# Score products that ask only for the visible columns in the four narrowest key tiles

## The chip, the cores and the metric

The kernel runs on the 8 cores of one Trainium2 chip, one launch, the same program on every core. A run's time is the device time of the slowest core. Nothing is exchanged between the cores while it runs. The kernel before takes 291.68 us (median of 3 runs, 290.41 to 296.19).

## The reference, cut to what matters

One layer: attention with rotary positions and a causal mask on 2048 tokens of 512 features in 16 heads of 32, a layer norm of the sum with the input, then a gated feed-forward of width 2048 and a second layer norm. The part that the change touches is

```python
scores = jnp.einsum('bhqd,bhkd->bhqk', q, k) * scale
causal = jnp.triu(jnp.ones((t, t), dtype=bool), k=1)
scores = jnp.where(causal[None, None], -jnp.inf, scores)
probs = jax.nn.softmax(scores, axis=-1)
y = jnp.einsum('bhqk,bhkd->bhqd', probs, v)
```

## The kernel before

Core c owns every eighth token, c, c + 8 and so on: TQ = 256 queries. Each core makes keys and values for all 2048 tokens itself (the first 150 us, `project_program`), then runs `attention_and_ffn_program`: the attention from about 151 to 224 us, the output product and first norm up to about 234 us, then the feed-forward, which ends the run.

The attention is a list of NE = 64 steps e. There are G = 4 groups of HG = 4 heads, and in a group 16 key tiles j of 128 keys, taken in order. Since queries are dealt out by eights, key tile j hides the first 16 * j of the core's 256 queries: `width(j)` = 256 - 16 * j are visible, `seen(e)` is their slice. Tiles 12 to 15 of each group have 64, 48, 32 and 16 visible queries. A step passes four engines:

- TensorE (PE), `scores(e)`: one product for each of 4 heads (L1016), with 128 keys as the stationary operand and the 256 queries as the moving one (100 rows: the two parts of key and query, and 4 rows that carry the negated maxima), into one of S3 = 3 pairs of PSUM banks. Then two small products (L1021) add the mask of the 16 columns on the diagonal. Those columns of the bank that lie before `first` are written and never read.
- ScalarE (ACT), L1243: exp of the visible columns alone, into one of PR = 4 buffers `probs`.
- TensorE, `values(e)` (L1049): four heads, each with 32 columns of `v_all` as stationary operand, the visible columns of `probs` moving. The trace shows each such product as two.
- VectorE (DVE), `add(e)` (L1308, L1305 for a group's first tile): adds `probs` to the running sum `acc`.

Each engine has its list written out, so order is fixed. PE issues two `scores` ahead, then two `values`, and so on (LEAD = 2); behind a group's first pair it takes `sums` of the group before (L1059). `scores(e)` waits for exp of step e - 3. The exp of step e waits for `scores(e)`, and for `values` and `add` of step e - 4, whose buffer it takes. DVE also holds, between adds, reciprocals (L1324, L1336) and divisions for the group before, two rounds of weight scaling (L1313, L1315), and copies (L1406). After the last tile PE goes on to the output products (`out_products`, L1093 and L1099), part of which stand ahead of the last `sums` and do not wait for it. SyncE loads the next keys when the scores that use a slot are done.

Of the kernel before, what the change touches and what calls it, by code (L numbers as in the profile page):

```python
# [15 lines left out]
P = 128  # L16
T = 2048
TQ = T // CORES
# [8 lines left out]
TB = BLK // P  # L27
# [9 lines left out]
NROW = MROW + HG  # L37
# [4 lines left out]
def width(j):  # L42

    return TQ - STRIP * j


def at_least(eng, sem, value):

    if value > 0:
        eng.wait_ge(sem, value)  # L50
# [55 lines left out]
def slot_of(s):  # L106

    return FIRST_SLOTS.get(s, s % NS)
# [684 lines left out]


LAST = (G - 1) * NJ
CAST_AT = {LAST + 9: 0, LAST + 13: 1}
TAIL_AT = {2 * n + 2: EARLY + n for n in range(NS - EARLY)}

# [11 lines left out]
def attention_and_ffn_program(nc, out, parts, scales, s_down, w_ffn, x_own, v_all, tail_rows, mask, ident16, ones, mean_of,  # L810
# [8 lines left out]
    with ExitStack() as ctx:  # L819
# [35 lines left out]
        first, second = slice(0, P), slice(P, TQ)  # L855
# [62 lines left out]
        def seen_of(j):  # L918

            return slice(TQ - width(j), TQ)  # L920

        def seen(e):
            return seen_of(ORDER[e % NJ])

        with nc.Block() as block:
# [20 lines left out]
            def _(pool):  # L946
# [12 lines left out]
                def low(g):  # L959
                    pool.wait_ge(y_hi_done, g + 1)  # L960
                    nc.gpsimd.tensor_tensor(y_lo[:, g, :], y[:, g % 2, :], y_hi[:, g, :].bitcast(F32),
                                            ALU.subtract).then_inc(y_lo_done, 1)
# [13 lines left out]
                for e in range(NE):  # L976
# [4 lines left out]
                    g, i = divmod(e, NJ)  # L981
                    if g and i == (13 if e >= LAST else 15):
                        low(g - 1)
# [16 lines left out]
            def _(pe):  # L1000
                def scores(e):
                    g, i = divmod(e, NJ)
                    j = ORDER[i]
                    s = g * NB + BLOCKS.index(j // TB)
                    if e == 0:
                        pe.wait_ge(q_loaded, 16)
                    if i in FIRST_USE:
                        pe.wait_ge(k_loaded[slot_of(s)], 16 * (s // NS + 1))
                        if EARLY <= s < NS:

                            pe.wait_ge(tail_done, s - EARLY + 1)

                    at_least(pe, exp_done, e - S3 + 1)
                    banks = ps[:, 2 * (e % S3):2 * (e % S3) + 2, :].rearrange("p a (n q) -> p a n q", q=TQ)
                    for h in range(HG):
                        nc.tensor.matmul(banks[:, h // 2, h % 2, :], k_slots[slot_of(s)][0:NROW, h, (j % TB) * P:(j % TB + 1) * P],  # L1016
                                         q_stack[0:NROW, h, g, :], start=(h % 2 == 0), stop=False)

                    first = seen(e).start
                    for a in range(HG // 2):  # L1020
                        last = nc.tensor.matmul(banks[:, a, :, first:first + STRIP], ident16[:], mask[:, 0:2, :], start=False,  # L1021
                                                stop=True)
                    last.then_inc(scores_ready, 1)

                def values(e):
# [6 lines left out]
                    if i == 0:  # L1032

                        at_least(pe, y_done, g - 1)
                    if e == LAST + NJ // 2:

# [17 lines left out]
                def sums(g, to, queries, adds):  # L1054

                    pe.wait_ge(added, adds)
                    for h in range(HG):
                        rows = slice(h * HD, (h + 1) * HD)
                        last = nc.tensor.matmul(ps_y[rows, to, 1, queries], ones[:, 0:HD], acc[:, g % 2, h, queries],  # L1059
                                                start=True, stop=True)  # L1060
                    last.then_inc(sums_ready, 1)
# [10 lines left out]
                for e in range(LEAD):  # L1072
                    scores(e)
                for pair in range(0, NE, LEAD):
                    for e in range(pair + LEAD, min(pair + 2 * LEAD, NE)):
                        scores(e)
                    for e in range(pair, pair + LEAD):
                        if e in SUM_AT:
                            mean_magnitudes(SUM_AT[e])
                    for e in range(pair, pair + LEAD):  # L1080
                        values(e)
                    if pair and pair % NJ == 0:
                        sums(pair // NJ - 1, (pair // NJ - 1) % 2, slice(0, TQ), pair)
                    if pair == LAST + 8:

                        sums(G - 1, (G - 1) % 2, first, pair)
# [14 lines left out]
                def turn(n):  # L1101
                    t, cols = parts_of_o[n]
                    pe.wait_ge(*((x1_by_act, 1) if n == 2 else (x1_by_dve, n + 1)))
                    for k in range((cols.stop - cols.start) // P):
                        last = nc.tensor.transpose(turned_x1[n][:, k, :], x1[:, t, cols.start + k * P:cols.start + (k + 1) * P],
                                                   ident[:])
                    last.then_inc(x1_turned, 1)

                def idle_products(count):

                    tile = weights("gate", 0)
                    for _ in range(count):
                        nc.tensor.matmul(ps_all[:, 4, :], tile[:, 0, :], early[0][:, 0:C], start=True, stop=True)
# [62 lines left out]
                turn(0)  # L1176
                pe.wait_ge(cast_by_act, len(CAST_AT))
                idle_products(8)
# [11 lines left out]
            def _(act):  # L1190
# [14 lines left out]
                def high(g):  # L1205
                    act.wait_ge(y_done, g + 1)
                    nc.scalar.activation(y_hi[:, g, :], y[:, g % 2, :], ACT.Copy).then_inc(y_hi_done, 1)
# [9 lines left out]
                def cast_early(n):  # L1217

                    q, side = divmod(n, 2)
                    cols = slice(side * INTER // 2, (side + 1) * INTER // 2)  # L1220
                    act.wait_ge(io_loaded, 16 * (w_ffn.shape[0] + 3))
                    act.wait_ge(scores_ready, LAST)
                    nc.scalar.activation(early[q][:, cols], ints[:, q, cols], ACT.Copy).then_inc(cast_by_act, 1)
# [11 lines left out]
                for e in range(NE):  # L1235
# [14 lines left out]
                    g, i = divmod(e, NJ)  # L1250
                    if e == LAST + 3:

                        act.wait_ge(sums_ready, G - 1)
                        nc.scalar.activation(moved[:], ps_y[:, (G - 2) % 2], ACT.Copy).then_inc(moved_out, 1)
                    if g and i == (12 if e >= LAST else 15):
                        high(g - 1)
                    if e in CAST_AT:
                        cast_early(CAST_AT[e])
                    if e == LAST + 15:
# [291 lines left out]
```

## Time and profile before

| | before |
|---|---|
| median of the runs | 291.68 us |
| the profiled execution's own time | 290.73 us |
| its span, slowest core (core 7) | 288.9 us |
| spans of the 8 cores | 286.6 to 288.9 us |
| granted TensorE clock, mean of a core | 0.990 to 0.995 |
| PE, DVE, ACT, POOL busy | 94%, 71%, 50%, 43% |

A page of the profile shows one execution on the slowest core. PE is matmul, PEld the load of stationary operands, which can overlap. Matmuls are pipelined, and the ends of their records are modelled, so that a busy PE is no proof that PE sets the pace; which engine waits for which is read from the waits and from the order of starts.

### The profile page before, as it was taken

What the parts mean: (1) busy time and instruction counts of PE and PEld (TensorE: products, weight loads), DVE (VectorE), ACT (ScalarE), POOL (GpSimd) and SP (SyncE); (2) the same over time, 40 slices, a digit from 0 to 9 for tenths busy, and PEclk for the clock granted to TensorE, in tenths of its full rate; (3) what the DMA queues carried; (4) which work ended last, traced back from release to release, by engine and by line L of the source; (5) the groups of instructions that cost most, each with busy time, mean ns of one, the idle gap of its engine ahead of it and who ended that gap; (6) DMA issues with size and microseconds to landing.
All of it is one profiled execution on the core that took longest, in us unless ns stands there. A gap on an engine that the chain in (4) does not pass through costs nothing. (4 is left out here: it accounts for less than half of the span.)

```text
span 288.9 us, 5499 instructions; the slowest of 8 cores (286.6 to 288.9 us)
## 1 busy us (share of the span) xinstructions
PE 271.4 (94%) x2065; PEld 215.3 (75%) x2065; DVE 204.1 (71%) x308; ACT 145.1 (50%) x243; POOL 123.3 (43%) x118
## 2 busy tenths in 40 slices
PE   8699999989999999999979999999998989999990
PEld 8367577888777777777867767778776878999970
DVE  0585678969976898895448989999998745531235
ACT  1675784157633223276529456585774546233320
POOL 2327777599833358998000232040311023423214
PEclk9999999999999999999999999999999999999997
DMA  5996334288099962569999999999910000000001
GB/s 62 313 275 134 76 125 107 112 306 274 15 321 233 279 178 109 207 162 247 266 297 242 244 266 238 227 239 238 224 51 0 3 1 0 2 0 2 1 0 73
DMA packets 15002, 44.42 MB, mean 154 GB/s; under 512 B 1952, under 2 KB 2464, under 8 KB 13216
## 3 DMA queue, kind: packets, MB, share of 16 engines
q1 hardware_dynamic: 14976, 44.07, 57.4%
q8 instruction: 16, 0.26, 0.4%
q14 instruction: 10, 0.08, 0.1%
HBM read 29.38 MB, written 14.68 MB: 153 GB/s over the span
## 5 line engine op out<-in xcount | busy, mean ns | idle before, releaser
L1308 DVE TENSOR_TENSOR at_acc<-at_probs,at_acc 128x960 f32<-128x960 f32 (+14 forms) x60 | 49.5, 825 | 4.5 <-ACT at_probs L1243 0.2
L1243 ACT ACTIVATE at_probs<-ps 128x1024 f32<-128x1024 f32 (+7 forms) x64 | 38.5, 624 | 24.1 <-DVE at_acc L1308 12.7
L732 DVE TENSOR_TENSOR pj_run_max<-ps,pj_run_max 128x896 f32<-128x896 f32 (+11 forms) x44 | 38.9, 884 | 11.6 <-PE ps L483 9.7
L435 PE MATMUL ps<-wv_hi,xt_hi 128*128 128x512 f32 x64 | 29.7, 464 | 0.5 <-ACT v_all L568 0.2
L435 PE MATMUL ps<-xt_hi,wk_hi 128*128 128x512 f32 x64 | 27.5, 430 | 0.8 <-issue 0.8
L990 POOL TENSOR_TENSOR wv_lo<-v_all,wv_lo 128x256 fp32r<-128x256 f32 x15 | 14.3, 951 | 32.1 <-ACT wv_lo L1292 32.1
L359 POOL TENSOR_TENSOR pj_rotated<-pj_rotated,pj_turned 128x512 f32<-128x512 f32 (+1 forms) x20 | 24.7, 1237 | 7.5 <-DVE pj_turned L721 7.1
L1450 DVE SCALAR_TENSOR_TENSOR v_all<-ps,s_gu,v_all 128x256 f32<-128x256 f32 x15 | 7.3, 484 | 27.4 <-PE ps L1138 25.8
L588 ACT ACTIVATE pj_k_hi<-pj_rotated 128x512 fp32r<-128x512 f32 x16 | 10.1, 632 | 30.5 <-POOL pj_rotated L359 30.4
L435 PE MATMUL ps<-wv_lo,xt_hi 128*128 128x512 f32 x64 | 25.2, 394 | 0.0
L435 PE MATMUL ps<-wv_hi,xt_lo 128*128 128x512 f32 x64 | 25.2, 393 | 0.0
L435 PE MATMUL ps<-xt_hi,wk_lo 128*128 128x512 f32 x64 | 25.1, 393 | 0.0
L435 PE MATMUL ps<-xt_lo,wk_hi 128*128 128x512 f32 x64 | 25.0, 390 | 0.0
L478 PE MATMUL ps<-pj_q_diag,pj_k_hi 128*128 128x256 f32 (+8 forms) x96 | 24.6, 339 | 0.2
L331 POOL TENSOR_TENSOR v_all<-v_all,pj_run_max 128x512 f32<-128x512 f32 x12 | 17.0, 1420 | 15.6 <-DVE v_all L680 15.5
L951 POOL TENSOR_TENSOR at_w_abs<-at_w_abs,at_w_sign 128x512 f32<-128x512 f32 x4 | 5.6, 1394 | 40.9 <-DVE at_w_abs L1315 40.9
L1049 PE MATMUL ps<-at_probs,v_all 128*32 128x256 f32 (+15 forms) x512 | 21.8, 286 | 0.3 <-ACT at_probs L1243 0.3
L373 POOL TENSOR_TENSOR pj_k_lo<-pj_rotated,pj_k_hi 128x512 fp32r<-128x512 f32 x16 | 21.1, 1322 | 0.0
L478 PEld LDWEIGHTS ps<-pj_q_diag,pj_k_hi 128*128 128x128 f32 x96 | 17.6, 188 | 4.5 <-issue 0.4
L568 ACT ACTIVATE v_all<-ps 128x512 f32<-128x512 f32 x16 | 9.2, 594 | 15.3 <-PE ps L435 15.2
L435 PEld LDWEIGHTS ps<-wv_hi,xt_hi 128*128 128x128 f32 x64 | 12.0, 188 | 5.6 <-DVE wv_lo L686 1.5
L1049 PEld LDWEIGHTS ps<-at_probs,v_all 128*32 128x32 f32 x512 | 11.4, 109 | 6.1 <-ACT at_probs L1243 3.9
(169 smaller groups left out, 626.3 us busy)
## 6 DMA issues: line engine op xcount, KB each, us to landing
parts<-pj_k_hi SPq DMA_DIRECT2D x32, 256.0 KB, 6.4
parts<-pj_k_lo SPq DMA_DIRECT2D x16, 256.0 KB, 6.1
xt_hi<-parts SPq DMA_DIRECT2D x5, 768.0 KB, 12.5
xt_lo<-parts SPq DMA_DIRECT2D x5, 768.0 KB, 13.4
v_all<-w_t SPq DMA_DIRECT2D x12, 256.0 KB, 7.5
x_raw<-x_t SPq DMA_DIRECT2D x6, 512.0 KB, 7.1
w_i<-w_ffn SPq DMA_DIRECT2D x4, 768.0 KB, 17.1
wk_lo<-parts SPq DMA_DIRECT2D x3, 768.0 KB, 16.4
```

The source lines that it names most:

```text
L331: nc.gpsimd.tensor_tensor(w_abs[:, n % 4, :], w_abs[:, n % 4, :], w_sign[:, n % 4, :], ALU.mult).then_inc(quant_done, 1)
L359: nc.gpsimd.tensor_tensor(rotated[:, u % 3, 0:w], rotated[:, u % 3, 0:w], turned[:, u % 2, 0:w], ALU.add).then_inc(rope_done, 1)
L373: nc.gpsimd.tensor_tensor(to, rotated[:, u % 3, 0:w], hi.bitcast(F32), ALU.subtract).then_inc(split_lo, 1)
L435: last = nc.tensor.matmul(to, lhs, rhs, start=(k == 0 and n == 0), stop=(k == KC - 1 and n == 2))
L478: nc.tensor.matmul(to, k_hi[:, (b % 2) * G + g, (j % TB) * P:(j % TB + 1) * P], q_diag[:, h:h + heads, g, TQ - made:], start=True, stop=False)
L568: nc.scalar.activation(v_all[:, b * TB + t, :], ps[:, bank_of(r), :], ACT.Copy).then_inc(values_copied, 1)
L588: nc.scalar.activation(k_hi[:, (b % 2) * G + g, :], rotated[:, u % 3, :], ACT.Copy).then_inc(split_hi, 1)
L732: nc.vector.tensor_tensor(there, here, there, ALU.max).then_inc(max_taken, 1)
L990: nc.gpsimd.tensor_tensor(fuse_lo[:, o % 2, :], fuse[:, o % 2, :], fuse_hi[:, o % 2, :].bitcast(F32), ALU.subtract).then_inc(fuse_lo_done, 1)
L1049: last = nc.tensor.matmul(ps_y[rows, to, 0, seen(e)], v_all[:, j, g * P + h * HD:g * P + (h + 1) * HD], probs[:, e % PR, h, seen(e)], star ...
L1243: nc.scalar.activation(to, here[:, :, :, seen(e)], ACT.Exp, scale=SCALE).then_inc(exp_done, 1)
L1308: nc.vector.tensor_tensor(a, p, a, ALU.add).then_inc(added, 1)
```

## The change

In `scores(e)` the four head products of a tile with at most 64 visible queries take only those as moving operand, and write only those columns. That is tiles 12 to 15 of each group, 16 of 64 tiles, 64 products. Loads of the stationary operand, the mask products, every wait and every other engine's list are unchanged.

```diff
+NARROW = 64
...
+                    first = seen(e).start
+                    asked = slice(first if width(j) <= NARROW else 0, TQ)
                     for h in range(HG):
-                        nc.tensor.matmul(banks[:, h // 2, h % 2, :], k_slots[slot_of(s)][0:NROW, h, (j % TB) * P:(j % TB + 1) * P],
-                                         q_stack[0:NROW, h, g, :], start=(h % 2 == 0), stop=False)
-
-                    first = seen(e).start
+                        nc.tensor.matmul(banks[:, h // 2, h % 2, asked],
+                                         k_slots[slot_of(s)][0:NROW, h, (j % TB) * P:(j % TB + 1) * P],
+                                         q_stack[0:NROW, h, g, asked], start=(h % 2 == 0), stop=False)
+
```

On PE, the first group's tiles 12 to 15 (names: `ps` PSUM, `wk_hi` a slot of keys, `q_stack` queries), before:

```order
L1016 MATMUL ps<-q_stack,wk_hi 128x256 x4
L1021 MATMUL ps<-mask,ident 128x2x16 x2
L1016 MATMUL ps<-q_stack,wk_hi 128x256 x4
L1021 MATMUL ps<-mask,ident 128x2x16 x2
L1069 MATMUL ps<-at_w_abs,mean_of 128x512
L1049 MATMUL ps<-at_probs,v_all 32x96 x4
L1049 MATMUL ps<-at_probs,v_all 32x80 x4
L1016 MATMUL ps<-q_stack,wk_hi 128x256 x4
L1021 MATMUL ps<-mask,ident 128x2x16 x2
L1016 MATMUL ps<-q_stack,wk_hi 128x256 x4
```

The same place with the change (line numbers are 3 higher):

```order
L1019 MATMUL ps<-q_stack,wk_hi 128x64 x4
L1024 MATMUL ps<-mask,ident 128x2x16 x2
L1019 MATMUL ps<-q_stack,wk_hi 128x48 x4
L1024 MATMUL ps<-mask,ident 128x2x16 x2
L1072 MATMUL ps<-at_w_abs,mean_of 128x512
L1052 MATMUL ps<-at_probs,v_all 32x96 x4
L1052 MATMUL ps<-at_probs,v_all 32x80 x4
L1019 MATMUL ps<-q_stack,wk_hi 128x32 x4
L1024 MATMUL ps<-mask,ident 128x2x16 x2
L1019 MATMUL ps<-q_stack,wk_hi 128x16 x4
```

Nothing changes place; only the width of the four products differs, and the number of products is the same.

## Rows read from the trace of the kernel before

**Rows 1.** The page: head, part 1 (busy us, share, count), part 2 (clock).
```profile
span 288.9 us, 5499 instructions; the slowest of 8 cores (286.6 to 288.9 us)
...
PE 271.4 (94%) x2065; PEld 215.3 (75%) x2065; DVE 204.1 (71%) x308; ACT 145.1 (50%) x243; POOL 123.3 (43%) x118
...
PEclk9999999999999999999999999999999999999997
```

**Rows 2.** Chain of waits in the attention: start us, length us, what.
```profile
183.31 0.35 PE ps L1049 x8
...
184.29 0.56 DVE at_acc L1308
...
223.03 0.31 DVE at_acc L1308
...
223.47 0.43 PE ps L1059 x8
```

**Rows 3.** Waits of DVE, 151 to 224 us: total us, times, longest.
```profile
DVE at_acc L1305 <- ACT at_probs L1243: 0.8, 1, 0.8
DVE at_inv L1336 <- PE ps L1059: 0.4, 1, 0.4
DVE at_acc L1308 <- ACT at_probs L1243: 0.2, 1, 0.2
```

**Rows 4.** Timeline of DVE: start us, us, instruction, idle time before it.
```profile
153.02 0.69 DVE L1305 COPY at_acc<-at_probs 128x1024 f32<-128x1024 f32 x1 [0.78 <-ACT at_probs L1243]
153.88 2.36 DVE L1308 TENSOR_TENSOR at_acc<-at_probs,at_acc 128x960 f32<-128x960 f32 x2 [0.17 <-ACT at_probs L1243]
...
222.18 0.35 DVE L1308 TENSOR_TENSOR at_acc<-at_probs,at_acc 128x192 f32<-128x192 f32 x1
```

**Rows 5.** Timeline of ACT: exp of the last group's tile 13.
```profile
219.66 0.31 ACT L1243 ACTIVATE at_probs<-ps 128x192 f32<-128x192 f32 x1
```

**Rows 6.** Stretches: us, then busy us (count) by engine, clock, DMA share, GB/s.
```profile
153.00:173.00 20.00, 19.64 (x257) 14.28 (x259) 18.52 (x22) 13.20 (x23) 4.38 (x3) 1.00 1.01 250
173.00:190.10 17.10, 16.87 (x231) 13.06 (x231) 15.89 (x21) 11.32 (x21) 3.95 (x3) 1.00 1.02 233
...
207.20:223.30 16.10, 15.14 (x218) 11.48 (x210) 15.16 (x24) 10.55 (x20) 2.60 (x4) 1.00 0.20 53
```

**Rows 7.** Timeline of PE: scores of the first group's tiles 14 and 15.
```profile
166.68 0.74 PE L1016 MATMUL ps<-q_stack,wk_hi 100*128 100x256 f32 x4
...
167.32 0.72 PE L1016 MATMUL ps<-q_stack,wk_hi 100*128 100x256 f32 x4
```

**Rows 8.** Chain: four score products, and four transposes of 128 columns.
```profile
167.47 0.57 PE ps L1016 x4
...
230.05 0.45 PE ps L1105 x4
```

**Rows 9.** Timeline of PE: output products of 256 columns.
```profile
226.17 0.28 PE L1093 MATMUL ps<-wv_hi,q_hi 128*128 128x256 f32 x1
226.29 0.28 PE L1093 MATMUL ps<-wv_hi,q_lo 128*128 128x256 f32 x1
```

**Rows 10.** Waits of the weight loads, 151 to 224 us.
```profile
PEld ps L1016 <- issue: 5.9, 16, 1.6
PEld ps L1049 <- ACT at_probs L1243: 3.9, 6, 0.8
```

**Rows 11.** Groups by form: first products, from 1.23 to 5.6, then 5.9 to 7.1 us.
```profile
L421 PE MATMUL ps<-ones,mean_of 128*128 128x128 f32 x20 | 4.6, 428 | 1.2 <-POOL ones L376 1.2
...
L421 PE MATMUL ps<-ones,mean_of 128*128 128x128 f32 x12 | 1.6, 286 | 0.0
```

**Rows 12.** Stretches of core 1 at its end, columns as in rows 6.
```profile
279.00:281.00 2.00, 0.11 (x1) 0.00 (x0) 1.97 (x4) 0.00 (x0) 0.95 (x1) 1.00 0.00 0
281.00:282.00 1.00, 0.00 (x0) 0.00 (x0) 0.77 (x4) 0.00 (x0) 1.00 (x3) 0.58 0.00 0
282.00:287.00 5.00, 0.00 (x0) 0.00 (x0) 1.89 (x5) 0.00 (x0) 1.12 (x2) 0.50 0.27 105
```

## The prediction

> **What bounds the kernel now.** I read the page first [rows 1]. PE is busy in 94% of the span, so it is tempting to say that any saving on PE is a saving of time. But a busy matmul row is modelled to its end, and the share is a mean over stages, so the question is put to the stage that is changed, the attention from 151 to 224 us.
>
> The chain of waits goes through that stage twice over [rows 2]. Up to about 184 us its pieces are PE's, with the last at 183.31; from 184.29 to 223.03 they are DVE's adds, and at 223.47 PE takes over with the last sums. By the chain alone, groups 0 and 1 would belong to PE and groups 2 and 3 to DVE. A chain names one predecessor at each step, however, and a second engine that is just as late doesn't show in it. So I asked DVE itself what it waited for [rows 3]. In 73 us it waited for an exp twice, 0.8 and 0.2 us, and for PE once, 0.4 us. The timeline says where [rows 4]: the two waits for exp stand before the adds at 153.02 and 153.88, tiles 0 and 1 of the first group. The 0.4 us for PE comes after the last tile, ahead of the last reciprocal. From 154 to 223.3 us DVE never lacks a tile, in the groups in which the chain names PE either.
>
> How much work lies ready for it? In the last group the exp of tile 13 (192 elements are 4 heads of 48 queries) starts at 219.66 and takes 0.31 us, so it is done at 219.97 [rows 5]; its add starts at 222.18 [rows 4]. The tile lay ready for 2.2 us. The stretches by group agree [rows 6]: DVE is busy 15.89 of 17.10 us in the second group and 15.16 of 16.10 in the last, and since it waits for nothing there, the rest is the step from one instruction to the next, 21 to 24 of them at 40 to 60 ns. DVE sets the pace of the attention, and PE is ahead of it: the loads of score operands stand idle 16 times for 5.9 us, those of value operands 6 times for 3.9 us behind exp, which itself waits for buffers that DVE has to free [rows 10].
>
> **The change, part by part.** Nothing is added or moved: 64 of the 256 score products ask for 64, 48, 32 or 16 columns in place of 256. No DMA, no wait and no instruction is added.
>
> What a narrow tile saves on PE: now two such tiles start 0.64 us apart (166.68 and 167.32) [rows 7], of which the chain gives the four products 0.57 [rows 8]. Each product loads its own 128 columns of keys, and the load stays as it is. How far the time follows the columns, no row shows for this product, so it is bounded. At the least nothing is saved, if the load already sets the spacing. At the most the time follows the columns: a mean of 40 of 256 columns leaves 0.09 of 0.57 us, a saving of 0.48. The nearest row is the four transposes, with 128 moving columns and a load each, which take 0.45 us [rows 8]: half the columns save only 0.12 us of 0.57. I take that, 0.12 us a tile, since it is the one row with the same load and fewer columns. A loss I exclude for the product by itself, because it has the same load and streams fewer columns of the same operands.
>
> So PE is freed of 16 x 0.12 = 1.9 us, between 0 and 16 x 0.48 = 7.7. What covers it is DVE's list, whose work and the steps between fill each of the stretches from 153 us on (18.52 us busy of 20.00 in the first) [rows 6] without a wait for PE. Each tile's exp may come 0.1 us sooner and then lies ready 2.3 us instead of 2.2. PE's next scores wait for exp, and exp for buffers that the adds free, so the freed time turns into longer waits of PE. It would be worth 0.12 us a tile if DVE's stock of ready tiles were gone, and it isn't anywhere after tile 1 of the first group, where no tile is narrow.
>
> Two side effects cost nothing. SyncE may issue the keys that follow a slot's last tile 0.1 us sooner, but the DMA engines are full up to about 209 us (share 1.01 to 1.02) [rows 6] and no DVE wait hangs on a key. The output products that PE takes early in the last group may start sooner, but they end before the last sums, which wait for DVE [rows 2].
>
> The sum: 290.7 us (the profiled execution) - 0 + 0 = 290.7, that is the median of the runs, 291.7 us, unchanged; this execution lies 0.95 us under that median.
>
> A rule of the skill beside this. Score-like products of 256 columns with their own load start 118 ns apart (226.17 and 226.29, and the next seven alike) [rows 9]. The Trainium skill, "TensorE: Matmul & The Clock Gate", section "Back-to-back issue gap", says that in a stream of loads and products the spacing comes from both together, and gives about 81 ns at 128 columns and 131 at 512; the 118 ns at 256 lies between. By its 81 ns, an estimate, four products would save 0.15 us rather than the 0.12 of the row, 2.4 us of PE in all, and the sum would still be 290.7.
>
> **The rivals.** *A, the clock falls (slower).* The narrow tiles thin out what TensorE streams at each group's end. The clock stands at its high level throughout the attention now (1.00 in every stretch) [rows 6], with PE at full-width products the whole time. That it can fall within the kernel's time scale, the run's own end shows: on core 1 the last product runs into 279 us, and the granted clock of 281 to 282 is 0.58, on its way to 0.50 (1.2 GHz) [rows 12]. Whether short products without a long gap bring it down, no row shows. The price: at the start 20 products take from 1.23 to 5.6 us, 0.22 us each, and 12 take 1.2 us later on, 0.10 each [rows 11], so a fall as long as that first stretch, 4.4 us at half pace, costs PE 2.2 us. At the ends of groups 0 to 2 the stock of 2.2 us that DVE has in hand would about cover it. It decides at the end of group 3: behind 223.47 PE is itself the chain, and a fall there is paid in full, 291.7 + 2.2 = 293.9. If DVE ran dry after all four, 291.7 + 8.8 = 300.5. Over 2%, 5.8 us, takes three uncovered falls or one that lasts 12 us. For it speaks that a narrow tile streams as little as a sixteenth of what it does now, on eight cores, each of which can be the slowest; against it, that PE has an instruction under way nearly all the time (16.87 of 17.10 us in the second group) [rows 6]. The Trainium skill, "TensorE: Matmul & The Clock Gate", section "A second HAM failure mode: psum-queue depth-cycling", tells of a kernel whose short pauses between groups of products let the clock swing between its two levels; no run here shows it yet.
>
> *B, PE binds after all (faster).* If the chain is right that groups 0 and 1 are PE's, the 8 narrow tiles there are worth 8 x 0.12 = 1.0 us, at most 8 x 0.48 = 3.8: 290.7, at most 287.9. Against it stand DVE's waits [rows 3]. To pass 2% all 16 tiles would have to pay, at nearly full price.
>
> *C, the products don't get shorter.* If the load sets the spacing wholly, not even PE changes. The time is that of the forecast, 291.7; it is told apart by the starts on PE.
>
> **How the numbers follow.** No change in time (C with it): 0.56. A: 0.36, of which 0.10 goes past 2%. B: 0.06, 0.02 of it past 2%. The rest, 0.02, for what I haven't thought of, half of it slower by over 2%. So faster 0.02, same 0.87, slower 0.11; 2% is about what a measurement of this kernel can tell from no change. The range starts at 290.0, the lowest run shown (290.4) less a small gain, and ends at 296.5, where two falls are uncovered (291.7 + 4.4 = 296.1), which leaves about 0.15 outside. The forecast alone has 290.4 to 292.8, the spread of undisturbed runs.
>
> **What would show it.** Right: the pieces of four narrow products in the chain or timeline shrink towards 0.45 us or less; DVE's waits for exp stay at two, about 1.0 us; the adds of the last group end 70 us after the first, as now; the waits of weight loads grow by some 2 us beyond the 9.8 [rows 10]. A is right if any core's mean clock falls below 0.98 or a stretch behind narrow tiles reads under 1.00, with wide products at twice their spacing. B is right if the adds move forward in groups 0 and 1. Wrong altogether: DVE's adds themselves change in length, or the tiles that aren't narrow change on PE at the high clock.

## The result, and the profile after

The changed kernel takes 295.21 us (median of 6 runs, 294.58 to 296.22) against 291.38 (6 runs, 290.41 to 296.19) before. The ratio is 1.014, with a 95% interval of 1.011 to 1.018: slower by 3 to 5 us, which is less than 2% and far from nothing. The time lies inside the range on record and outside the likeliest forecast's own, 290.4 to 292.8. Ratios and their intervals, here and below, leave out executions that fell into a slower state with a lower clock on a whole die, and compare with the kernel before as it ran beside the same run (in the experiments medians of 291.12 to 292.36 us), while a time in us is the median of all executions.

The page of the profiled execution (296.15 us) has lines that answer to [rows 1]. Line numbers of the changed kernel are 3 higher.

```profile
span 294.2 us, 5499 instructions; the slowest of 8 cores (288.0 to 294.2 us)
...
PE 276.5 (94%) x2065; PEld 217.9 (74%) x2065; DVE 203.3 (69%) x308; ACT 144.9 (49%) x243; POOL 124.6 (42%) x118
...
PEclk9999999999999999999999999679798899999997
```

PE streams fewer columns and is busy 5.1 us longer (276.5 for 271.4). The clock line says why: where [rows 1] had nines to the end, there are now a 6, a 7, another 7 and two 8 in the attention. The mean clocks of the cores say the same, 0.966 to 0.988 for 0.990 to 0.995.

The stretches of core 3, cut where its clock changes (columns as in [rows 6]):

```profile
173.00:185.30 12.30, 11.74 (x158) 9.39 (x154) 11.46 (x15) 7.71 (x16) 1.97 (x1) 1.00 1.03 242
185.30:195.60 10.30, 10.30 (x89) 7.05 (x87) 8.01 (x11) 5.00 (x8) 3.81 (x3) 0.50 1.01 247
195.60:205.80 10.20, 10.20 (x150) 8.41 (x149) 7.90 (x12) 6.66 (x13) 0.00 (x0) 1.00 1.01 230
205.80:209.20 3.40, 3.40 (x25) 1.78 (x24) 1.32 (x3) 0.53 (x2) 0.00 (x0) 0.50 0.53 145
209.20:226.30 17.10, 16.47 (x257) 13.30 (x257) 16.06 (x21) 12.29 (x21) 4.79 (x4) 1.00 0.01 1
226.30:229.70 3.40, 3.40 (x16) 1.97 (x15) 2.20 (x8) 0.31 (x1) 0.56 (x1) 0.50 0.02 5
```

Three times the clock stands at its low level (0.50, 1.2 GHz), each time behind the narrow tiles of a group: the second, the third and the last. In the first of these stretches PE gets through 89 products in 10.3 us, in the next, as long and at the high level, through 150. The timeline of PE shows what the engine did before and after the first fall (four narrow tiles' last two, then wide ones):

```profile
183.07 0.62 PE L1019 MATMUL ps<-q_stack,xt_lo 100*128 100x32 f32 x4
183.54 0.22 PE L1024 MATMUL ps<-mask,ident 128*128 128x32 bf16 x2
183.60 0.59 PE L1019 MATMUL ps<-q_stack,xt_lo 100*128 100x16 f32 x4
...
186.72 1.22 PE L1019 MATMUL ps<-q_stack,wk_hi 100*128 100x256 f32 x4
187.74 0.28 PE L1024 MATMUL ps<-mask,ident 128*128 128x32 bf16 x2
187.86 1.20 PE L1019 MATMUL ps<-q_stack,wk_hi 100*128 100x256 f32 x4
```

The wide tiles of the third group start 1.14 us apart; at the high level they are 0.64 apart [rows 7]. What it costs DVE stands in its waits, 151 to 228 us on core 3:

```profile
DVE at_w_sign L1316 <- PE ps L1072: 2.8, 1, 2.8
DVE at_acc L1311 <- ACT at_probs L1246: 2.8, 2, 2.6
...
DVE at_acc L1308 <- ACT at_probs L1246: 0.8, 1, 0.8
```

and in its timeline, where the two long ones stand:

```profile
196.61 1.96 DVE L1311 TENSOR_TENSOR at_acc<-at_probs,at_acc 128x768 f32<-128x768 f32 x2 [2.60 <-ACT at_probs L1246]
...
207.88 0.69 DVE L1316 SCALAR_TENSOR_TENSOR at_w_sign<-ps,at_w_sign 128x512 f32<-128x512 f32 x1 [2.84 <-PE ps L1072]
```

Against [rows 3] there are two new waits, of 2.6 us for an exp of the third group and of 2.8 us for the weight means (L1072, two products of 512 columns, whose results DVE scales the weights with). Not all of these 5.4 us is lost: before, DVE's add of the third group's tile 2 takes 1.99 us (192.19, core 7) while POOL subtracts (L956, 191.94 to 193.24), and on core 3 here, with most of POOL's subtraction in DVE's wait (193.34 to 195.14), it takes 1.09. The chain of waits, which had DVE's adds from 184.29 to 223.03 [rows 2], is now PE's from the first fall on, and passes through those means twice:

```profile
183.73 0.56 DVE at_acc L1311
184.77 1.49 PE ps L1072 x2
186.79 1.15 PE ps L1019 x4
...
205.95 1.89 PE ps L1072 x2
...
227.98 0.59 PE ps L1062 x8
```

In this execution five of the eight cores fall in the middle. A good measure for each core is the time from the start of its first add to the end of its last, 70.30 us before (core 7, 153.02 to 223.32):

| core, after | low level in the attention: start, length (us) | first to last add | from there to the end |
|---|---|---|---|
| 6 | 220.5, 3.4 | 70.29 | 66.7 |
| 1 | 217.4, 6.8 | 70.28 | 67.9 |
| 4 | 217.8, 6.8 | 70.28 | 67.8 |
| 0 | 184.4, 10.2; 225.4, 3.4 | 73.84 | 66.7 |
| 2 | 182.7, 10.2; 223.7, 3.4 | 73.79 | 66.7 |
| 7 | 183.2, 10.2; 203.7, 3.4 | 74.77 | 65.6 |
| 5 | 184.4, 10.2; 204.9, 3.4; 225.4, 3.4 | 74.92 | 66.7 |
| 3 | 185.3, 10.2; 205.8, 3.4; 226.3, 3.4 | 74.96 | 66.7 |

Before, core 7 had 70.30 and 65.6. Core 3 thus pays 4.7 us up to the last add and 1.1 behind it, and began 0.5 us earlier: its span is 5.3 longer (294.2 for 288.9). The three cores without a fall in the middle have 70.28 to 70.29: neither gain nor loss from the narrow tiles themselves.

### The profile page after: what moved, and what is told of

It reads as the page before. It is cut to its first block and busy times, and to the rows that moved or that the text cites. A ratio compares the mean times of both kernels' runs of the same rounds, so it can differ in the third digit from the quotient of the medians.

```text
span 294.2 us, 5499 instructions; the slowest of 8 cores (288.0 to 294.2 us)
## 1 busy us (share of the span) xinstructions
PE 276.5 (94%) x2065; PEld 217.9 (74%) x2065; DVE 203.3 (69%) x308; ACT 144.9 (49%) x243; POOL 124.6 (42%) x118
## 5 line engine op out<-in xcount | busy, mean ns | idle before, releaser
L1311 DVE TENSOR_TENSOR at_acc<-at_probs,at_acc 128x960 f32<-128x960 f32 (+14 forms) x60 | 48.5, 809 | 7.0 <-ACT at_probs L1246 2.8
L1052 PE MATMUL ps<-at_probs,v_all 128*32 128x256 f32 (+15 forms) x512 | 23.2, 300 | 0.6 <-ACT at_probs L1246 0.6
L1052 PEld LDWEIGHTS ps<-at_probs,v_all 128*32 128x32 f32 x512 | 12.0, 115 | 7.9 <-ACT at_probs L1246 3.1
```

The source lines that it names most:

```text
L1052: last = nc.tensor.matmul(ps_y[rows, to, 0, seen(e)], v_all[:, j, g * P + h * HD:g * P + (h + 1) * HD], probs[:, e % PR, h, seen(e)], star ...
L1311: nc.vector.tensor_tensor(a, p, a, ALU.add).then_inc(added, 1)
```

## The experiments

Three questions. Does the clock fall because fewer columns are streamed, or because PE pauses or is short of instructions? What does each group's fall cost? And why was the fall in the middle paid, when DVE has tiles in hand?

### Columns, or something else

**fill**: the change, with two more products in each narrow tile that stream the columns no longer asked for. Their results are overwritten.

```diff
+                    if asked.start:
+                        for a in range(HG // 2):
+                            nc.tensor.matmul(banks[:, a, :, 0:first], k_slots[slot_of(s)][0:NROW, a, (j % TB) * P:(j % TB + 1) * P],
+                                             q_stack[0:NROW, 0:2, g, 0:first], start=True, stop=True)
```

> The change, and ahead of each narrow tile's four products two more that stream the columns no longer asked for into the unread part of the same banks: as many columns a tile as before, six products in place of four. Columns theory (short products thin out what TensorE streams, the clock falls, PE starves DVE): the clock stays high to the run's end on all cores (means 0.99), the time is that of the kernel before, 291.4 us, up to 1 us more if PE's stock doesn't cover the two extra loads. Pauses theory (PE is done sooner and its longer waits bring the clock down): the extra work fills the waits, the same time and clock. Neither (the narrow products cost time by themselves, the clock is a by-product): at least the 295.2 us of the change.

**shortfill**: the same two products, with 32 columns each (`0:STRIP` for `0:first`).

> The same six products a narrow tile as in the run with filled columns, but the two extra ones stream 32 columns each. The two kernels differ in columns alone, and PE has more instructions and loads to do here than in the kernel before. Columns theory: the clock falls behind the narrow tiles as with the change, means 0.965 to 0.99, time 295 to 297 us. Pauses theory: PE waits less than before the change, so the clock stays at 0.99 and the time is 291.4 to 292.5 us.

The one row of each for core 4, 150 to 230 us (columns as in [rows 6]), fill first:

```profile
150.00:230.00 80.00, 79.74 (x1014) 63.20 (x1012) 70.98 (x97) 50.70 (x88) 14.86 (x13) 1.00 0.65 169
```

```profile
150.00:230.00 80.00, 79.74 (x973) 61.39 (x973) 65.33 (x88) 47.26 (x83) 14.75 (x12) 0.87 0.69 169
```

PE is busy for the same 79.74 us in both, with the same list of products; only the columns of two products a tile differ. The clock is 1.00 with them and 0.87 without. The 80 us of shortfill hold stretches at the low clock, in which PE is busy longer for the same work, so the stretch ahead of them counts more: from 150 to 167.4 us, up to its first fall on this core (167.6), PE is busy 17.40 of 17.40 us in both, with 219 products in shortfill and 214 in fill. Over the eight cores fill has 1.00 on seven, shortfill 0.87 to 0.98 on all. The eighth of fill, core 2, fell at 154.8 us for 6.8 us, ahead of every narrow tile, so that fall isn't the change's. shortfill takes 300.15 us (ratio 1.027, 1.022 to 1.032), the slowest of all and over the 295 to 297 expected: two more loads and products a tile, and a fall on every core. fill takes 294.78 (1.011, 1.005 to 1.016), where the columns theory expected at most 1 us over the kernel before. With the clock kept, its undisturbed cores still have 72.1 to 72.6 from first to last add: the 32 extra products with loads of their own cost 1.8 to 2.3 us. So fill separates the causes and does not win the time back.

**pairs**: the kernel before, with two products of 512 columns in the narrow tiles in place of four of 256. Each takes the keys of one head for two heads' queries, so the scores of heads 1 and 3 are left out there.

```diff
-                    for h in range(HG):
-                        nc.tensor.matmul(banks[:, h // 2, h % 2, :], ..., q_stack[0:NROW, h, g, :], ...)
+                    for h in range(0, HG, 2 if width(j) <= 64 else 1):
+                        n = 2 if width(j) <= 64 else 1
+                        nc.tensor.matmul(banks[:, h // 2, h % 2:h % 2 + n, :], ..., q_stack[0:NROW, h:h + n, g, :], ...)
```

> The kernel before, but in tiles 12 to 15 two products of 512 columns in place of four of 256: as many columns, half the loads. It takes the keys of heads 0 and 2 for all four heads there, so it leaves out the scores of heads 1 and 3 in those tiles. PE is done with such a tile about as soon as with the change (0.43 us for two products 215 ns apart, against 0.47 for four loads of 117). Columns theory: the clock stays at 0.99 on every core, the time is that of the kernel before within 0.5 us. Pauses theory: PE waits as much as with the change, so the clock falls behind the narrow tiles (means 0.965 to 0.988), 3 to 4 us slower.

```profile
150.00:230.00 80.00, 77.56 (x956) 55.54 (x955) 70.94 (x96) 51.69 (x89) 14.97 (x14) 1.00 0.77 185
```

That is core 0; the clock is 1.00 on all eight. PE is busy less than in shortfill (77.56 us for 79.74; over the eight cores 77.56 to 78.20 for 79.14 to 80.00) and loads less (55.54 for 61.39), so it has more pauses, and the clock stays. In the changed kernel, where it falls, PE is busy 76.99 to 78.11 us, about as long as here. The time from first to last add is 70.3 on every core, the run 291.49 us (0.998, 0.996 to 1.000). Together the three runs leave the columns: neither the pauses, nor the number of products, nor the loads go with the fall.

**one_fill**: only one of fill's two products, for the half of the banks with heads 0 and 1.

```diff
+                    if asked.start:
+                        nc.tensor.matmul(banks[:, 0, :, 0:first], k_slots[slot_of(s)][0:NROW, 0, (j % TB) * P:(j % TB + 1) * P],
+                                         q_stack[0:NROW, 0:2, g, 0:first], start=True, stop=True)
```

> The change, and ahead of each narrow tile's four products one that streams 384 to 480 columns into the unread part of one bank: about half of the columns no longer asked for, one extra load in place of two. Columns theory: the clock falls rarely or not at all; with one load less than in the run with two fillers PE spends 0.1 to 0.2 us less on each of 16 tiles, so the time lies between the kernel before and that run, 0 to 2 us over the kernel before. If half the columns aren't enough, falls come back, 2 to 4 us over it.

In between, in clock and in time: in the attention 1.00 on four cores, 0.98 on three, 0.94 on core 1 (which fell at 154.3 us, ahead of every narrow tile, and at 222.6). 293.71 us, 1.006 (1.002 to 1.010).

### Which group pays

**only_last**: the change in the last group alone (`width(j) <= NARROW and g == G - 1`).

> Narrow products in the last group alone. Columns theory with the forecast's place (a fall counts only behind the last group, where PE is the chain): the whole 3.8 us remains, 295 us. Columns theory as the trace of the changed kernel reads (falls of 10 us behind the second group, 3.4 us behind the last): one fall of 3.4 to 7 us a core, 0.3 to 1.3 us, 291.7 to 292.7 us, means 0.983 to 0.99. By tile count alone: a quarter of 3.8, 292.3 us.

**only_second**: the change in the second group alone (`... and g == 1`).

> Narrow products in the second group alone (its tiles 12 to 15). Columns theory as the trace reads: on most cores one fall of 10 us from about 183 us on, DVE waits 2 to 4 us for PE and exp, time 293.5 to 294.5 us. Forecast's covering (a fall in the middle is hidden by the 2.2 us that DVE has in stock): 291.4 to 291.9. By tile count alone: 292.3 us.

**narrowest_two**: the change with `NARROW = 32`, so for the two narrowest tiles of each group.

> Only the tiles with 32 and 16 visible queries ask for fewer columns. Columns theory: half as much is taken from what TensorE streams at each group's end, so falls are fewer: means 0.98 to 0.995, 0 to 1.5 us slower than the kernel before. A price per narrow tile whatever the clock does: half of the change's 3.8 us, 1.9 us slower on every core with the clock at 0.99.

| run | us | ratio (95%) | first to last add | from there to the end |
|---|---|---|---|---|
| only_last | 294.16 | 1.007 (1.003 to 1.011) | 70.3 to 70.4 on 7 cores | 66.5 to 67.7 |
| only_second, cores 0 to 4 (fell for 10.2 us) | 294.86 | 1.006 (1.003 to 1.009) | 74.2 to 74.4 | 65.6 |
| only_second, core 5 (fell for 3.4 us) | | | 71.53 | 65.6 |
| only_second, cores 6 and 7 (did not fall) | | | 70.3 | 65.6 |
| narrowest_two | 294.03 | 1.007 (1.003 to 1.012) | 70.3 on 5 cores, 71.35, 71.36, 74.26 | 66.7 on most |

only_last does what the prediction's rival A said of the last group: nothing is lost up to the last add, and 0.9 to 2.1 us behind it. (Core 5 fell at 189.3 us, ahead of its narrow tiles, and has 74.9.) Its ratio means some 2 us, more than the 0.3 to 1.3 expected: on three cores the fall lasted 6.8 us. only_second shows that the larger loss comes from the middle. Core 0, stretches around its fall, and its waits of DVE from 150 us on:

```profile
173.00:182.00 9.00, 9.00 (x124) 6.71 (x124) 8.21 (x10) 6.04 (x9) 1.97 (x1) 1.00 1.03 246
182.00:196.00 14.00, 13.45 (x139) 9.27 (x131) 12.12 (x18) 7.57 (x14) 2.97 (x3) 0.63 1.02 225
196.00:206.00 10.00, 10.00 (x145) 8.09 (x141) 7.85 (x12) 6.46 (x12) 0.84 (x1) 1.00 1.02 226
```

```profile
DVE at_w_sign L1316 <- PE ps L1072: 3.0, 2, 2.3
...
DVE at_acc L1311 <- ACT at_probs L1246: 2.1, 2, 1.9
```

DVE has the same two waits as in the changed kernel, for the means and for an exp. Core 5, whose fall took 3.4 us, waits for the means alone:

```profile
DVE at_w_sign L1316 <- PE ps L1072: 1.1, 2, 0.6
```

and its adds end 1.2 us later. Narrow tiles in half the places (narrowest_two) bring the clock down on seven cores, mostly once and in the last group, and cost some 2 us by the ratio, where 0 to 1.5 was expected. It is no price of the narrow tiles as such: core 6, which did not fall, has 70.30 from first to last add and 65.65 behind it.

### Why the stock did not cover it

The prediction let 2.2 us of ready tiles absorb a late PE. These three runs make PE late with no change of the clock: the kernel before, with extra products of 512 columns ahead of one `scores`, 10 or 24 of them ahead of the third group's first (e = 32), or 10 ahead of the second group's tile 14 (e = 30). Their results are overwritten.

```diff
+                    for _ in range(10 if e == 32 else 0):
+                        nc.tensor.matmul(banks[:, 0], k_slots[slot_of(s)][0:NROW, 0, (j % TB) * P:(j % TB + 1) * P],
+                                         q_stack[0:NROW, 0:2, g, :], start=True, stop=True)
```

> The kernel before, and 10 extra products of 512 columns (215 ns each, 2.15 us of PE) ahead of the scores of the third group's first tile, where the low clock stands with the change; the clock stays high. It prices a late PE without a fall. Covering by DVE's stock, as the forecast had it (2.2 us of ready tiles): the 70.3 us from first to last add stay, same time. If the stock doesn't carry: up to 2.15 us more, as the changed kernel's falls of 3.4 us (1.7 us of PE) cost 1.2 us in the middle of the attention.

> As the run before with 24 extra products (5.2 us of PE), about what a fall of 10.2 us at half pace takes from PE. With a stock of 2.2 us: 3.0 us more from first to last add. With a stock of 0.5 us, as the 1.2 us paid for a fall of 3.4 us say: 4.7 us. The changed kernel's falls of 10.2 us cost 4.0 us.

> The 10 extra products stand two tiles earlier, ahead of the scores of the second group's tile 14, and so ahead of the weight means that DVE takes at tile 12 of that group. If DVE's first shortage is that of the means (the changed kernel waits 2.8 us for them once), the cost here is higher than in the run with the products at the third group's first tile, 1.5 to 2.2 us; if only exp matters, it is the same or nothing.

How late PE really is, I read from the distance of the means to the next value products behind the insert: 2.71 us before (185.33 to 188.04), 5.01 with 10 (184.27 to 189.28), 8.21 with 24 (185.53 to 193.74). So PE is late by 2.30 and 5.50 us. The clock stays at 1.00 in the attention of every core.

| run | PE late | DVE waits: exp of the third group's first tile; means | first to last add | paid | us, ratio (95%) |
|---|---|---|---|---|---|
| pe_late_2us | 2.30 | 0.65; 1.12 | 72.35 | 2.05 | 292.49, 1.004 (1.001 to 1.007) |
| pe_late_5us | 5.50 | 3.85; 1.1 | 75.5 | 5.2 | 295.84, 1.015 (1.009 to 1.021) |
| pe_late_2us_earlier | 2.3 | none; 1.6 | 72.0 | 1.7 | 292.39, 1.005 (1.002 to 1.008) |

Timeline of DVE and PE in pe_late_2us, core 2:

```profile
189.82 0.69 DVE L1308 COPY at_acc<-at_probs 128x1024 f32<-128x1024 f32 x1 [0.65 <-ACT at_probs L1246]
...
204.73 0.69 DVE L1316 SCALAR_TENSOR_TENSOR at_w_sign<-ps,at_w_sign 128x512 f32<-128x512 f32 x1 [1.12 <-PE ps L1072]
```

```profile
203.59 1.10 PE L1072 MATMUL ps<-at_w_abs,mean_of 128*128 128x512 f32 x2
```

At the group's border DVE has 1.65 us in hand (2.30 - 0.65, and 5.50 - 3.85 alike). The stock of tiles is there, near the 2.2 of the prediction. But 15 us on DVE takes the means, which PE makes in its own order at 203.59. They end at 204.69, and DVE starts at 204.73, after 1.12 us of waiting. The rows of the kernel before say how little PE has in hand there, PE and then DVE of core 7:

```profile
185.33 1.10 PE L1069 MATMUL ps<-at_w_abs,mean_of 128*128 128x512 f32 x2 [0.23 <-DVE at_y L1332]
...
202.40 1.10 PE L1069 MATMUL ps<-at_w_abs,mean_of 128*128 128x512 f32 x2
```

```profile
201.84 0.41 DVE L1332 TENSOR_TENSOR at_y<-ps,at_inv 128x256 f32<-128x256 f32 x1
...
203.76 0.68 DVE L1313 SCALAR_TENSOR_TENSOR at_w_sign<-ps,at_w_sign 128x512 f32<-128x512 f32 x1
```

The means end at 203.50 and are taken at 203.76: a margin of 0.26 us. More lead on PE could not widen it. The means wait for DVE's division of the group before (L1332, done at 202.25), and DVE takes them three adds later, 1.36 us behind their start, of which they need 1.10. On core 4 of the changed kernel, not yet fallen, PE comes to them earlier and waits:

```profile
199.76 1.10 PE L1072 MATMUL ps<-at_w_abs,mean_of 128*128 128x512 f32 x2 [0.34 <-DVE at_y L1335]
```

DVE takes these at 201.12, 1.36 us behind their start again. The margin reproduces the table: 2.30 - 0.26 = 2.04 (2.05 paid), 5.50 - 0.26 = 5.24 (5.2 paid). PE, once late, does not catch up: counted from the value products ahead of the insert (185.30 for 186.35 before), the means start 2.24 us late, 18 us on. pe_late_5us pays more than either of its expectations, 3.0 and 4.7. The earlier insert pays less than the later one, 1.7, where more was expected, since the second group's means had waited 0.23 us for DVE before, which PE gets back: 2.30 - 0.26 - 0.23 = 1.81.

The same sum prices the falls. From the start of the second group's means to that of the third's PE needs 17.07 us before (185.33 to 202.40). Core 0 of the changed kernel needs 20.85 (184.98 to 205.83), is 3.78 late, and pays 3.54: 3.78 - 0.26 = 3.52. Core 3 is 3.96 late (184.77 to 205.80), its means take 2.04 for 1.10 in the second fall, and it pays 4.66: 3.96 + 0.94 - 0.26 = 4.64. Core 5 of only_second, with a fall of 3.4 us, is 1.46 late (184.00 to 202.53) and pays 1.22: 1.46 - 0.26 = 1.20. So all that a fall in the middle costs is due by those means, the wait for exp included.

### DVE's own work

If DVE sets the pace, time comes back by taking work from DVE. Its two copies of constants (L1406, 1.22 us each, in the first group) can go to ACT. The two kernels are the kernel before with the copies behind the exp of tiles 2 and 4, as early as they stood on DVE, or behind those of tiles 7 and 13 (shown):

```diff
+                    if e in (7, 13):
+                        nc.scalar.activation(k_slots[EARLY + e // 13][MROW:P], tail_rows[MROW:P].unsqueeze(2).to_broadcast(
+                            [P - MROW, HG, BLK]), ACT.Copy).then_inc(tail_done, 1)
...
-                    if e in TAIL_AT:
-                        nc.vector.tensor_copy(k_slots[TAIL_AT[e]][MROW:P], ...).then_inc(tail_done, 1)
```

> The kernel before with its wide products; the two copies of constant rows into key slots 4 and 5 (1.22 us each on DVE, in the first group) are made by ACT behind the same steps' exp. If DVE sets the attention's pace, as the forecast has it, the adds end 2.4 us sooner and the time falls by 2.0 to 2.4 us. If PE sets the pace in the first two groups, as the chain of waits has it, nothing or a little is gained (under 0.5 us), and ACT's copies may delay exp.

> The kernel before, with DVE's two copies of constant rows made by ACT behind the exp of tiles 7 and 13 of the first group, where ACT stands idle for over 1 us and DVE has tiles in hand (behind tiles 2 and 4 they delayed exp and DVE waited 4.5 us). If DVE sets the pace in the first group too: up to 2.4 us less from first to last add, 289.5 to 291 us. If PE and ACT set it there (chain of waits): 0 to 0.5 us less.

Early, it missed: 293.45 us, 1.004 (1.002 to 1.005). ACT needs 1.91 us for a copy, its exp are late, and DVE waits for them (core 3):

```profile
DVE at_acc L1311 <- ACT at_probs L1243: 4.5, 5, 2.3
```

Later, when ACT has tiles in hand, it pays: 289.51 us, 0.995 (0.991 to 0.998), for 291.12 of the kernel before beside it, a small gain, but clear of the noise. Core 3:

```profile
DVE at_acc L1308 <- ACT at_probs L1243: 0.8, 1, 0.8
DVE at_acc L1311 <- ACT at_probs L1243: 0.6, 2, 0.5
DVE at_w_sign L1316 <- PE ps L1069: 0.6, 2, 0.3
```

Its adds take 68.8 us from first to last on six cores, 1.5 less, of the 2.4 that the copies took. A part of the rest stands in these rows: now it is the means again for which DVE waits. On two cores the clock fell once (189.5 and 219.1 us), with all products wide. That needs no change of the kernel: in 5 of 25 executions of the kernel before beside this run, and in 3 of its own 10, one core's mean clock is below 0.984 and its span 289.3 us or more. Whether PE's longer waits make it more frequent, these numbers are too few to say.

## Where the prediction held and where it missed: point by point

**DVE sets the pace, and a saving on PE is worth nothing: held.** On cores 1, 4 and 6, where the clock stays up until the last group's end, the adds take 70.28 to 70.29 us for 70.30. The saved PE time became waits of the weight loads: on core 4, 148 to 222 us, 14.7 us in all, for 13.2 on the same core before (150 to 224, as its adds begin 2 us later), 1.5 more (predicted: some 2). pairs says it again from the other side: PE loads less, and the adds don't move. But PE is ahead by less than was thought: with 2.4 us taken off DVE (copies_later) the adds end 1.5 sooner, and DVE waits for the means.

**What a narrow tile saves: about right.** Two tiles with 64 and 48 columns start 0.57 us apart, with 32 and 16 columns 0.54, where wide ones have 0.65 (core 4: 161.31 and 161.88, 163.89 and 164.43, 165.36 and 166.01). That is 0.08 and 0.11 a tile, 1.5 us in all, for the predicted 0.12 and 1.9. The estimate from the Trainium skill, "TensorE: Matmul & The Clock Gate", section "Back-to-back issue gap", 0.15 a tile, was further off than the row of the transposes. Rival C (no saving) falls, and rival B (PE binds in the first two groups) with it: the saving is there and moves no add.

**The choice between "no change" and rival A: wrong.** "No change in time" had 0.56, A 0.36, and A happened. What tipped it was that PE has an instruction under way nearly all the time. The clock did not go by that here: PE is busy for 79.74 of 80 us in shortfill too, at 0.87. The section "A second HAM failure mode: psum-queue depth-cycling" of the same page tells of short pauses between groups of products that make the clock swing between two levels. The swing is what the trace now shows (1.00, 0.50, 1.00); that pauses bring it, this kernel doesn't bear out, since pairs pauses more than shortfill and stays at 1.00, while shortfill falls on every core.

**The price of A: the step that failed** is "At the ends of groups 0 to 2 the stock of 2.2 us that DVE has in hand would about cover it." It was two errors. A stock of tiles covers only what DVE takes from the stock. The weight means come from PE in order, with 0.26 us to spare, and the rows for that lay in the trace of before: I had read the adds against exp, and not the other product that DVE takes from PE. Two of the late-PE runs show that all but about 0.3 us is paid by the third group's means, and the third that all but 0.6 is paid, with the second group's. And the fall was not as long as the start stretch, 4.4 us, but 10.2 us in the middle, at half pace at most 5.1 us of PE, measured at the third group's means 3.7 to 4.3. only_second pays 3.9 to 4.1 for it, the changed kernel 3.5 on the cores that have it alone in the middle (0 and 2). A second one behind the third group costs 0.9 to 1.1 more (74.77 to 74.96 for 73.84): on core 3 it begins at 205.80, with the means, which then take 2.04 us for 1.10.

**"A fall there is paid in full" behind the last group: held.** 1.1 us behind a fall of 3.4, 2.2 behind one of 6.8 (cores 6, 1 and 4); the 2.2 of the forecast fits the longer. So A's 293.9 had the place with the small price, and the 295.2 is the middle's. That the range still holds the time is in part luck: its end, 296.5, stood for two falls of 2.2 us paid in full, and on the slowest core it was 4.7 us in the middle, from two falls, and 1.1 behind the last.

**Open.** Behind the first group the clock never fell in the changed kernel, on any core, though its narrow tiles are as narrow; in shortfill it fell there on three (at 167.6, 169.6 and 170.7 us). In fill, one_fill and only_last the clock fell on one core each ahead of any narrow tile (154.8, 154.3 and 189.3 us), so a fall there has another cause, which no run here tests; single cores of the kernel before show a low mean clock too. Nor does any run tell why some cores fall and others don't in one execution.

## What to carry to other kernels

Before you cut columns from an engine that isn't the bound, look at what else its stream does: here 64 shorter products saved 1.5 us that nobody waited for and cost half the clock in stretches of 3.4 to 10.2 us. Slack is not one number for a pair of engines: read, for each kind of product that the bound engine takes from the other, when it was ready and when it was taken, and the smallest of these margins (0.26 us, not 2.2) is the slack. Where the bound engine itself releases that product, as here, no lead of the other engine widens it. Where the bound engine is known, move its work to one with stock in hand, at a place where that one is ahead (289.51 us), not where it is just as short (293.45).

## What was unexpected of the hardware

- With 16 columns in place of 256 four products with loads of their own still keep a tile at 0.54 us in place of 0.65: the columns are a small part of their spacing here, and yet it is the columns that went with the clock.
- A fall in the middle lasted 10.2 us on ten of the eleven cores that fell behind the second group in the changed kernel and in only_second taken together, though on core 3 wide products fill PE again from 186.7 us (10.30 us busy of 10.30 at 0.50). The other lengths in these runs are 3.4 and 6.8 us.
- The same copy of 32 x 2048 constants took 1.22 us on DVE and 1.91 on ACT.
